# Static order of steps derived anew with shifted due times, and an inverse root with two refinements for three

### What does this kernel compute?

```python
# layer 0, for each image
xp = x @ w_in + b_in
h = gelu(batch_norm(depthwise_3x3(x)))
offset, mask = h @ w_off + b_off, softmax(h @ w_msk + b_msk)     # 4 groups x 9 taps
y = bilinear_gather(pad(xp), offset, mask) @ w_out + b_out
x = x + gamma1 * layer_norm(y)
x = x + gamma2 * layer_norm(gelu(x @ w_fc1 + b_fc1) @ w_fc2 + b_fc2)
# layer 1
n = layer_norm(t)                                                # t: 3136 tokens of x
s[i, j] = tanh(n_i @ W1[:128] + n_j @ W1[128:] + b1) @ w2 + b2   # 16 hidden units, j < i
t = t + (exp(s) / sum(exp(s))) @ n
n = layer_norm(t)
t = t + experts(n)     # 64 experts, each takes its 8 best of the 3136 tokens, softmax over tokens
def layer_norm(z): return (z - mean(z)) / sqrt(var(z) + 1e-5)
```

### What does the change do?

The inverse root starts from the same guess by bits and then takes one ordinary refinement (two instructions) and one of a higher order (three instructions) in place of three ordinary ones (six). The factor that its last step needs is folded into the first constant. The scheduler gets new constants: the shares and urgencies of the due times, how much longer each engine's steps are taken to last, VectorE's four normalising steps taken as 0.25 us shorter, a shift of the due time for each kind of step, another table of shifts for the last image, and other times for the routing and expert steps. The steps themselves, their number and what each waits for stay as they are.

```diff
--- before.py
+++ after.py
@@ -45,6 +45,7 @@
 HALF_ROWS = 2 * H
 PLACES = 4
 FLOOR_MAGIC = 8388608.0
+CUBIC = 2.5 / 1.5, 1.25, 2.25
 RSQRT_MAGIC = 1597463007.0 - 2.0 ** 30 - 2.0 ** 22
 
 
@@ -113,9 +114,9 @@
 STEPS = E // PER
 LATE_SLOTS = 4
 SLOTS_AT = tuple((FRONT + BEHIND) // 2 * 2 - (i + 1) * 2 * PER * HID for i in range(4))
-ROUTE_AT = (2.0, 5.0, 8.0, 11.0)
-EXPERT_GAP = .2
-COMBINE_GAP = 1.0
+ROUTE_AT = (-0.545, 6.52, 6.931, 11.0)
+EXPERT_GAP = 0.362
+COMBINE_GAP = 1.3113
 LOW = -3.0e38
 CUT = 448
 
@@ -204,16 +205,29 @@
 
 
 
-DUE_BLOCKS = 24.6
+DUE_BLOCKS = 24.6015
 EARLY_BANKS = 4
-CHAIN_URGENT = 2.262
-SAMPLE_URGENT = 1.269
-READY = 0.714
-SHARE = (1.689, 8.934, 34.382)
-CHAIN_BEGIN = 0.625
+CHAIN_URGENT = 2.1378
+SAMPLE_URGENT = 1.2845
+READY = 0.6423
+SHARE = (1.7467, 9.1891, 36.6917)
+CHAIN_BEGIN = 0.7177
 HANDOFF = 0.1
 TENSOR_HANDOFF = 0.1
-STRETCH = {"pe": 1.15, "act": 1.0, "dve": 1.0}
+STRETCH = {'pe': 1.0643, 'act': 1.0429, 'dve': 1.0068}
+SHIFT = {
+    "offsets": -1.585, "finish": 1.282, "x_in": 0.427, "mlp_out": -0.139, "score": 2.312, "rows": -0.208,
+    "exp": -0.038, "turn_mid": -0.409, "logits": 0.116, "turn_norm": -1.445, "weights": 2.055, "keys": -0.202,
+    "weigh": -0.199, "image_in": 1.111, "hidden": -1.276, "route": -0.205, "project_in": 0.325, "unit": -0.173,
+    "norm2": 0.947, "norm": 0.238, "hat": -0.346,
+}
+LATE_SHIFT = {
+    "keys": 0.169, "mix": -0.818, "conv": 2.294, "image_in": 1.194, "logits": -0.114, "patches": -0.924,
+    "norm2": 0.433, "finish": -0.379, "mask": 0.74, "turn_norm": -1.101, "turn_mid": 0.971, "project_in": -0.815,
+    "exp": -0.787, "weigh": 0.388, "unit": -0.664, "offsets": -0.081, "norm": 0.039, "values": -0.08,
+    "score": 1.305, "mlp_out": -1.184, "x_in": -0.48, "rows": 1.943, "near": -0.158, "hidden": 0.26,
+    "turn": -1.113, "sample": -0.032,
+}
 DMA_US = 2.3
 TABLE_US = 1.3
 GATHER_US = 1.25
@@ -233,8 +247,8 @@
     ("pe", "turn_norm"): .35, ("pe", "keys"): .9, ("pe", "route"): .35, ("pe", "logits"): .45,
     ("dve", "image_in"): .7, ("dve", "project_in"): .7, ("dve", "patches"): .8, ("dve", "offsets"): 4.7, ("dve", "weights"): 4.0,
     ("dve", "rows"): 2.0, ("pe", "hat"): .9, ("dve", "hat"): .8, ("pe", "near"): 1.3, ("dve", "near"): 1.4,
-    ("dve", "weigh"): 3.1, ("dve", "sample"): 2.7, ("dve", "turn"): .35, ("dve", "mix"): 3.9, ("dve", "turn_mid"): .35, ("dve", "mlp_out"): 3.9, ("dve", "norm"): 3.2,
-    ("dve", "turn_norm"): .35, ("dve", "keys"): 1.1, ("dve", "mask"): .35, ("dve", "finish"): 1.1, ("dve", "norm2"): 2.9, ("dve", "route"): .4, ("dve", "logits"): .4,
+    ("dve", "weigh"): 3.1, ("dve", "sample"): 2.7, ("dve", "turn"): .35, ("dve", "mix"): 3.65, ("dve", "turn_mid"): .35, ("dve", "mlp_out"): 3.65, ("dve", "norm"): 2.95,
+    ("dve", "turn_norm"): .35, ("dve", "keys"): 1.1, ("dve", "mask"): .35, ("dve", "finish"): 1.1, ("dve", "norm2"): 2.65, ("dve", "route"): .4, ("dve", "logits"): .4,
     ("act", "conv"): .6, ("act", "offsets"): .3, ("act", "hidden"): 1.3,
     ("dve", "u_max"): 3.5, ("dve", "u_match"): 3.5, ("dve", "u_differ"): 4.2, ("act", "u_exp"): 2.9, ("dve", "u_mul"): 4.5,
     ("pe", "u_turn"): .9, ("dve", "u_turn"): .7, ("pe", "u_pool"): 2.0, ("dve", "u_pool"): .4,
@@ -315,7 +329,7 @@
         due["norm2", k] = end + .25
         due["finish", k], due["route", k], due["logits", k] = end + .2, end + .3, end + .4
         free = begin + span
-    return due
+    return {step: at + SHIFT.get(step[0], 0.0) for step, at in due.items()}
 
 
 def needs():
@@ -690,6 +704,8 @@
     times, period = schedule
     late, late_due = late_steps(units_of(images))
     due, need = {**due_times(), **late_due}, {**needs(), **late}
+    for step in due_times():
+        due[step] += LATE_SHIFT.get(step[0], 0.0)
 
     def due_of(n, step):
         return n * DUE_BLOCKS + due[step]
@@ -824,7 +840,7 @@
         bst = sb("bst", [P, 6])
         mv = sb("mv", [P, 2])
         rstd = sb("rstd", [P, 1])
-        newton = sb("newton", [P, 2])
+        newton = sb("newton", [P, 3])
 
         key_rep = sb("key_rep", [P, EARLY * P + S])
         query = sb("query", [P, NBLK * A])
@@ -1331,15 +1347,20 @@
 
             def rsqrt(src, r):
 
-                v.tensor_scalar(newton[:r, 0:1], src, EPS, -0.5, ALU.add, ALU.mult)
+                v.tensor_scalar(newton[:r, 0:1], src, EPS, -0.5 / CUBIC[2], ALU.add, ALU.mult)
                 settle()
                 v.tensor_scalar(rstd[:r].bitcast(I32), newton[:r, 0:1].bitcast(I32), -0.5, RSQRT_MAGIC, ALU.mult, ALU.add)
                 settle()
-                for _ in range(3):
-                    v.scalar_tensor_tensor(newton[:r, 1:2], rstd[:r], rstd[:r], newton[:r, 0:1], ALU.mult, ALU.mult)
-                    settle()
-                    v.scalar_tensor_tensor(rstd[:r], newton[:r, 1:2], 1.5, rstd[:r], ALU.add, ALU.mult)
-                    settle()
+                v.scalar_tensor_tensor(newton[:r, 1:2], rstd[:r], rstd[:r], newton[:r, 0:1], ALU.mult, ALU.mult)
+                settle()
+                v.scalar_tensor_tensor(rstd[:r], newton[:r, 1:2], 1.5, rstd[:r], ALU.add, ALU.mult)
+                settle()
+                v.scalar_tensor_tensor(newton[:r, 1:2], rstd[:r], rstd[:r], newton[:r, 0:1], ALU.mult, ALU.mult)
+                settle()
+                v.scalar_tensor_tensor(newton[:r, 2:3], newton[:r, 1:2], CUBIC[0], newton[:r, 1:2], ALU.add, ALU.mult)
+                settle()
+                v.scalar_tensor_tensor(rstd[:r], newton[:r, 2:3], CUBIC[1], rstd[:r], ALU.add, ALU.mult)
+                settle()
 
             def moments(src, r):
```

### What does the profiler show before the change?

One profiled execution on the slowest core, in us unless ns is written; L12 is line 12 of the kernel. 1 busy time (PEld: TensorE's weight loads), 2 busy tenths in 40 slices (PEclk: granted clock), 3 DMA queues, 4 the chain that ended last, 5 costly groups with the idle time before them and its releaser, 6 DMA issues.

```text
span 9414.3 us, 165264 instructions
## 1 busy us (share of the span) xinstructions
PE 6918.3 (73%) x48865; PEld 3486.6 (37%) x48865; DVE 6964.7 (74%) x20557; ACT 6748.9 (72%) x8220; POOL 6470.3 (69%) x6668
## 2 busy tenths in 40 slices
PE   5577857777767778677777777777776777767786
PEld 2233423333333333333333333333333333333444
DVE  5778766787767876778768877678767887787742
ACT  1367867688857888578876788668885788757790
POOL 4777776777767777677767777677776776767600
PEclk7778978899988999799888999889997898989896
DMA  3222221222222222222212222222222222334426
GB/s 82 61 77 71 61 60 54 77 71 61 62 58 82 61 62 60 66 78 62 58 56 75 73 61 60 58 81 63 62 60 64 80 60 65 97 87 129 139 90 195
DMA packets 557958, 700.93 MB, mean 74 GB/s; under 512 B 256288, under 2 KB 370848, under 8 KB 554912
## 3 DMA queue, kind: packets, MB, share of 16 engines
q0 software_dynamic: 213248, 437.16, 16.5%
q1 hardware_dynamic: 343808, 252.98, 9.5%
HBM read 576.74 MB, written 112.84 MB: 73 GB/s over the span
## 4 chain that ended last, share of the span: by engine, by line
POOL 43%; issue 19%; DVE 18%; PE 6%; DVEq 6%; ACT 6%; DMA 2%; SPq 1%; POOLq 0%; ACTq 0%
POOL pool_mem L1285 43%; DVEq L1304 5%; ACT tanh L1832 5%; DVE pool_mem L1516 3%; DVE y L1525 2%; DVE newton L1339 2%; PE score_ps L2022 2%; DVE rstd L1341 1%; DVE pool_mem L1503 1%; PE side_ps L1962 1%; PE value_ps L2051 1%; DVE bst L1346 1%; DVE expoT L1593 1%; PE side_ps L2134 1%; DVE mv L1348 1%
## 5 line engine op out<-in xcount | busy, mean ns | idle before, releaser
L1832 ACT ACTIVATE tanh<-key_rep,query 128x896 f32<-128x896 f32 (+7 forms) x6400 | 5538.4, 951 | 1500.5 <-DVEq L1304 911.4
L1285 POOL DMA_INDIRECT pool_mem<-patches_even,pool_mem x3332 | 3237.6, 972 | 1244.0 <-issue 1006.5
L1285 POOL DMA_INDIRECT pool_mem<-patches_odd,pool_mem x3332 | 3232.5, 970 | 1243.8 <-issue 1001.4
L2022 PE MATMUL score_ps<-tanh,score_w 128*32 128x512 f32 (+3 forms) x24320 | 2786.0, 569 | 526.3 <-ACT tanh L1832 502.6
L2022 PEld LDWEIGHTS score_ps<-tanh,score_w 128*32 128x32 f32 x24320 | 711.6, 115 | 2071.3 <-issue 1240.4
L1516 DVE TENSOR_TENSOR pool_mem<-pool_mem 128x384 f32<-128x384 f32 (+1 forms) x2352 | 1086.3, 530 | 368.7 <-DMA pool_mem<-patches_even,pool_mem 181.2
L1525 DVE TENSOR_REDUCE y<-pool_mem 128x64 f32<-128x2304 f32 x392 | 998.8, 2548 | 23.3 <-issue 7.1
L1962 PE MATMUL side_ps<-near_map,hatT 112*64 112x480 f32 x3136 | 845.5, 665 | 180.3 <-DVEq L1304 172.6
L2051 PE MATMUL value_ps<-values,expoT 128*128 128x129 f32 (+1 forms) x5200 | 830.4, 303 | 143.9 <-DVE expoT L1593 88.7
L2051 PEld LDWEIGHTS value_ps<-values,expoT 128*128 128x128 f32 (+1 forms) x5200 | 724.4, 209 | 247.1 <-DVE expoT L1593 132.5
L1339 DVE SCALAR_TENSOR_TENSOR newton<-rstd,newton 128x1 f32<-128x1 f32 (+1 forms) x2403 | 531.1, 221 | 200.6 <-issue 18.6
(11 more groups left out here) (190 smaller groups left out, 7412.6 us busy)
## 6 DMA issues: line engine op xcount, KB each, us to landing
pool_mem<-in_weight SPq DMA_DIRECT2D x64, 1024.0 KB, 7.5
pool_mem<-patches_even,pool_mem POOLq DMA_INDIRECT x3332
pool_mem<-patches_odd,pool_mem POOLq DMA_INDIRECT x3332
patches_even<-pool_mem SPq DMA_DIRECT2D x104, 256.0 KB, 2.0
patches_odd<-pool_mem SPq DMA_DIRECT2D x104, 256.0 KB
pool_mem<-in_x SPq DMA_DIRECT2D x56, 224.0 KB
x_tok<-in_x SPq DMA_DIRECT2D x192, 64.0 KB
x_d<-x SPq DMA_DIRECT2D x192, 64.0 KB
```

The costliest lines, as they stand in the source:

```text
L1285: pool.indirect_dma_start(gathered[:, b, j * 4 * CG:(j + 1) * 4 * CG], None, patches_flat[int(odd)], bass.IndirectOffsetOnAxis(ap=index[:, ...
L1832: nc.scalar.activation(tanh[:, TANH_AT[ui][0]:TANH_AT[ui][1]], key_rep[:, lo:lo + w], ACT.Tanh, bias=query[:, col:col + 1]).then_inc(tanh_ ...
L2022: last = mm(score_ps[32 * col:32 * col + 32, ci % 2, lo:hi], score_w[:, place], tanh[:, TANH_AT[ui][0] + lo:TANH_AT[ui][0] + hi], start=pl ...
```

### How long did it take before?

| | |
|---|---|
| median of 3 runs | 9395.58 us (9388.38 to 9395.75) |
| the profiled execution, its own time | 9416.08 us |
| its span | 9414.3 us |
| PE busy | 6918.3 us (73%), granted clock 0.873 |
| DVE (VectorE) busy | 6964.7 us (74%), 20557 instructions |
| ACT (ScalarE) busy | 6748.9 us (72%) |
| POOL (GpSimd) busy | 6470.3 us (69%), 6668 instructions |
| chain of waits that ended last | POOL 43%, issue 19%, DVE 18%, PE 6%, DVEq 6%, ACT 6% |
| mean DMA rate | 74 GB/s |

### What happened to the run time?

Change in run time: -3.5%.

The change takes the kernel from 9395.7 us to 9070.92 us (medians of 8 runs each, 9064.63 to 9084.25 after): the ratio is 0.9654, with a 95% interval of 0.9644 to 0.9665. The forecast was 9270 us, in a range of 9140 to 9375 us. The direction held and the size did not: 325 us were won where 125 us were forecast.

What follows compares the result with a forecast made beforehand. GpSimd's stream of gathers was taken to bound the kernel; 9395.6 us less 117 us of waits (new order and shorter root together) and 8 us at the end gave about 9270 us, range 9140 to 9375 us.

Steps and rivals of the forecast that it cites:

- The bound: GpSimd's stream of gathers, 89.2 to 8958 us: 391.1 us are waits for VectorE's sums, the most the order can win there.
- the share of the waits: GpSimd's 391.1 us of waits for VectorE's sums: 30% of them, 117 us, taken as won.
- both parts together: The shorter inverse root on VectorE and the scheduler's new order, together forecast to win 117 us of GpSimd's waits.
- a heap of work ahead of the sum: VectorE given much work before a sum, making GpSimd's few long waits, longest 23.9 us; changed due times can spread it.
- half a pair: VectorE's inverse root: one 0.54 us pair removed, one instruction of about 0.27 us added, 0.27 us less per root.
- The 8 us at the end: Last image's attention and experts behind the last gather, 456 us without gathers: some 8 us less forecast.
- The strongest way to the other side: New order adds two longest waits per image, 382 us at worst; half, less 117 us, ends near 9470 us; slower 0.09.

### Why was the prediction right in direction and wrong in size?

The main cause of the measured outcome is the new static orders, that of the loop above all. They emptied the time in which GpSimd waits for a slot that VectorE has yet to sum: 391.1 us before, 32.0 us after. These 359 us are the whole gain of the profiled executions (341 us in all, because the end became longer). From 1200 to 7400 us, inside the loop, the waits fell from 255.8 to 0.9 us. With the new orders and the old root the kernel took 9111.88 us, 3.1% less than before; with the shorter root and the old orders 9370.2 us, 0.4% less.

**The bound was read rightly.** The forecast said that GpSimd's stream of gathers bounds the kernel, that 391.1 us of it are waits for sums, and that no order can win more than that ahead of the last gather. The gathers and their gaps took 8477 us before and 8482 us after, and the last one starts 356 us earlier. On why an order can't touch them, the Trainium skill, "DMA: Bandwidth & Descriptors", section "SWDGE vs HWDGE vs iDMA", says that for DMAs issued from GpSimd a core of GpSimd computes the descriptors in software. The trace doesn't show the descriptors, but it agrees as far as it goes: a gather keeps GpSimd busy for 944 to 947 ns in the median in every order tried.

**The step that failed is the share of the waits.** The forecast took 30% of 391.1 us, 117 us, for both parts together. It measured 359 us, 92%. That share came from no row. In the image of the loop that was read, 33 of some 46 us of waits are two long ones, 18.1 and 15.0 us, in one stretch where VectorE is behind, and a third of 9.6 us comes earlier; elsewhere in the image GpSimd hardly waits for it. The waits in the loop did not shrink by a share: they went as a whole, with the new orders (2.1 us left with the old root) and nearly so with one constant changed (13.1 us left). In the steady loop the image took 1102.8 us before and 1059.9 us after (half of the time between first gathers two images apart, 2266.1 to 4471.6 us and 2224.8 to 4344.5 us).

**What put VectorE behind** was shown in part. The forecast took it for a heap of work ahead of the sum. Every engine takes its steps strictly in the derived order. Before, a weighing (the step that multiplies the gathered samples by their weights) stood ahead of steps that could have run; VectorE stood still for 7.2 us until that gather landed, and TensorE 7.7 us behind it. With that one step of each image moved four places back the kernel took 9357.2 us (0.4% less), and the first long wait fell by 6.7 us. With the two late sums brought forward and nothing else, the two waits fell from 33.1 to 15.6 us, a third grew from 1.2 to 18.3 us, and the kernel was 0.2% slower. So these waits measure how far VectorE as a whole is behind, and not the place of the one sum. That the heap of norms in that stretch, six between the last two late sums, is the rest of it was read from the trace and not tested by itself.

**Most of the gain needs no shift by kind of step.** With one number of the scheduler changed, TensorE's steps taken at their listed length and not 1.15 times as long, the kernel took 9146.54 us, 2.8% less, four fifths of the whole gain with no shift and the old root. The old order was made for lengths of TensorE's steps that are too long: they add up to 989.4 us per image with the factor and to 860.4 us without it, and TensorE was busy for 822.8 us (the gaps inside its steps not counted). With the factor 1.15 the scheduler itself arrived at 1094.2 us from image to image, without it at 1046.6 us, and with all the new constants at 1041.25 us, which is the time that it assumes for the 833 gathers of an image (1.25 us each). The chip's periods were 1102.8, 1062.9 and 1059.9 us. The forecast never asked for the scheduler's period. Between 1.15 and 1.0 no other value was run, and what the shifts would bring with the factor 1.15 kept was not tested.

**The shorter root was mis-sized a little, and its worth was judged rightly.** The forecast priced the added instruction at half a pair, 0.27 us; it is some 0.23 us, and the root is 0.32 us shorter, not 0.27 us. That makes some 256 us for 801 roots, of which 36 us reached the time when the shorter root was the only change, and some 40 us on top of the new orders (9111.88 to 9070.92 us). The Trainium skill, "VectorE: DVE Perf Modes", section "Rules for kernel authors", advises to keep down the number of chained VectorE instructions rather than the semaphores between them. The trace agrees that one instruction less pays on VectorE itself: on 128x1 numbers an instruction of 0.16 us starts 0.23 to 0.25 us ahead of the next, one of 0.22 us 0.29 us ahead. But only about a seventh of VectorE's saving is seen in the kernel's time.

**The 8 us at the end did not come.** From the last gather to the end it takes 472 us, 16 us more than before, where 8 us less were forecast. The forecast left out that the last image's new table of shifts moves work behind the last gather: 2856 matmuls lie there after, 2572 before. With that table and the new routing and expert times put into the kernel before, nothing was gained (9411.9 us, for 9406.18 us on that chip): the last gather is 24 us earlier and the rest 20 us longer. With them taken out of the kernel after, the end takes 443 us, 14 us less than before, and the last gather comes 35 us later; the 9080.82 us in all aren't clearly different from 9070.92 us.

**The strongest way to the other side** was a worse order that gives each image two more of the longest waits. It did not come about, and no run here tells how likely it was. Its sum, near 9470 us, took off 117 us for the shorter root, though the forecast had set those 117 us for both parts together; the root alone brought 36 us.

### What carries over to other kernels?

Where an engine that bounds the kernel waits in few, long pieces for one that has slack elsewhere, a new order can win all of these waits and not only a share, as it did here. Check it against the period at which the scheduler itself arrives: if that already stands above the bound, as 1094.2 us did above 1041.25 us, the order was made that way. Before tuning many priorities of a list scheduler, test the lengths that it assumes, one factor at a time, against the busy time in the trace. Moving two late sums forward here only moved the wait to the next one; look for the standstill ahead of it.

### What did the runs show of the hardware that was not expected?

GpSimd's pace hardly depended on the order of the other engines: 6664 gathers with their gaps, waits for sums left out, took 8477 us before and 8482 us after, about 1.27 us each, with a mean DMA rate of 74 and 77 GB/s. In all nine kernels run they took between 8458 and 8498 us. TensorE's granted clock over the span was 0.873 before and 0.884 after, and TensorE's busy time for the same 48865 matmuls fell from 6918.3 to 6808.0 us; the same matmuls ran a little faster, which no run tested by itself. In the kernel before the granted clock is 0.79 in the very stretch in which GpSimd waits and TensorE is busy for 53.51 of 85 us; it is 0.80 in the stretch after, where GpSimd doesn't wait.
